# Attention scores as 32 by 64 row tiles, and a new bank map for the chunk loop

**Profiler page.** How to read it: one execution, slowest core, us unless ns; L and a number is a source line. 1 busy time by engine, 2 the same in 40 slices (tenths; PEclk the granted TensorE clock), 3 DMA queues, 4 the chain that set the end, 5 groups by cost and what they waited for, 6 DMA issues and landing times. The chain is left out here.

```text
span 2242.8 us, 34361 instructions
## 1 busy us (share of the span) xinstructions
PE 2150.2 (96%) x13619; PEld 1699.4 (76%) x13619; DVE 1196.8 (53%) x1838; ACT 714.9 (32%) x1096; POOL 518.7 (23%) x309
## 2 busy tenths in 40 slices
PE   7999999999999999977599999999999999999998
PEld 5777777777777777755378888888888888888886
DVE  6666666667666666677863344333344343443311
ACT  3233333233333333344333323222233222323221
POOL 2332333333323333331211202112111121111111
PEclk9999999999999999998699999999999999999999
DMA  6112222121122221211043314233132332233311
GB/s 211 40 39 76 76 75 76 42 73 58 57 76 75 75 66 49 75 39 57 1 141 94 94 48 113 56 75 94 44 106 56 84 94 50 91 74 75 75 19 19
DMA packets 65745, 159.16 MB, mean 71 GB/s; under 512 B 5564, under 2 KB 5948, under 8 KB 65692
## 3 DMA queue, kind: packets, MB, share of 16 engines
q1 hardware_dynamic: 51356, 124.93, 16.6%
q0 software_dynamic: 14336, 33.56, 8.4%
HBM read 107.09 MB, written 51.31 MB: 71 GB/s over the span
## 5 line engine op out<-in xcount | busy, mean ns | idle before, releaser
L53 PE MATMUL ps_e<-xgt_hi,w_hi 128*128 128x512 f32 x1024 | 404.4, 395 | 2.8 <-DVE xgt_lo L1403 2.8
L55 PE MATMUL ps_e<-xgt_hi,w_lo 128*128 128x512 f32 x1024 | 399.2, 390 | 0.0
L54 PE MATMUL ps_e<-xgt_lo,w_hi 128*128 128x512 f32 x1024 | 399.0, 390 | 0.0
L1423 DVE TENSOR_TENSOR hm<-ps_e,silu 128x512 f32<-128x512 f32 x128 | 88.5, 692 | 527.3 <-PE ps_e L55 526.6
L53 PEld LDWEIGHTS ps_e<-xgt_hi,w_hi 128*128 128x128 f32 x1024 | 192.4, 188 | 41.0 <-DVE xgt_lo L1403 3.0
L55 PEld LDWEIGHTS ps_e<-xgt_hi,w_lo 128*128 128x128 f32 x1024 | 192.5, 188 | 40.6
L54 PEld LDWEIGHTS ps_e<-xgt_lo,w_hi 128*128 128x128 f32 x1024 | 192.8, 188 | 38.0
L163 POOL DMA_INDIRECT x_in<-xn_rows,idx x64 | 74.7, 1167 | 617.9 <-issue 230.7
L53 PE MATMUL ps<-xt_hi,wqk_hi 128*128 128x512 f32 x512 | 212.2, 414 | 4.0 <-DVE xt_lo L874 4.0
L433 ACT ACTIVATE q_sb<-ps,qk_bias 128x512 f32<-128x512 f32 x64 | 44.0, 687 | 528.7 <-PE ps L55 528.7
L1293 ACT ACTIVATE h_hi<-hm 128x512 fp32r<-128x512 f32 x128 | 80.9, 632 | 392.5 <-DVE hm L1423 392.5
(11 more groups left out here) (167 smaller groups left out, 3787.0 us busy)
## 6 DMA issues: line engine op xcount, KB each, us to landing
xn<-in_w SPq DMA_DIRECT2D x48, 512.0 KB, 3.3
raw<-in_w SPq DMA_DIRECT2D x48, 512.0 KB, 3.3
xn_rows<-xn SPq DMA_DIRECT2D x16, 1024.0 KB, 5.2
x_res<-in_x SPq DMA_DIRECT2D x16, 1024.0 KB, 5.2
out_rows<-x_res SPq DMA_DIRECT2D x16, 1024.0 KB, 4.3
x_in<-in_x SPq DMA_DIRECT2D x15, 1024.0 KB, 7.8
x_res<-in_wqk SPq DMA_DIRECT2D x3, 512.0 KB, 6.3
x_in<-in_x SPq DMA_DIRECT2D x2, 512.0 KB, 3.8
```

Of the source, the lines that this page charges most:

```text
L53: nc.tensor.matmul(out, w_hi, x_hi, start=start, stop=False)
L54: nc.tensor.matmul(out, w_hi, x_lo, start=False, stop=False)
L55: return nc.tensor.matmul(out, w_lo, x_hi, start=False, stop=stop)
L1423: v.tensor_tensor(hm[:, m % 2, :], ps[:, 2 * (m % 2) + 1, :], silu[:, m % 2, :], ALU.mult).then_inc(hm_ready, 1)
```

**Timings so far.**

- time, median of 3 runs: 2242.33 us (2240.72 to 2243.92)
- time of the profiled execution: 2244.61 us
- span of that execution: 2242.8 us
- mean granted TensorE clock: 0.984
- TensorE (PE) busy: 2150.2 us, 96%
- VectorE (DVE) busy: 1196.8 us, 53%
- ScalarE (ACT) busy: 714.9 us, 32%
- GpSimd (POOL) busy: 518.7 us, 23%
- score matmuls (L601), whole span: 2048 records, 126.3 us busy, 387 ns each
- idle of TensorE ahead of them: 11.9 us

**Task.**

```python
# x: (2, 4096, 512), taken as windows of W = 64 tokens; H = 16 heads, hd = 32
qkv = xw @ qkv_w + qkv_b
attn = jnp.einsum('bnqhd,bnkhd->bnhqk', q, k) * scale
attn = attn + _rel_pos_bias(rel_bias, W)[None, None]
attn = jax.nn.softmax(attn, axis=-1)
out = jnp.einsum('bnhqk,bnkhd->bnqhd', attn, v)
return out @ proj_w + proj_b
# experts, on xn as (8192, 512); capacity 1024
scores = (x_flat @ Wg.T).T
top_vals, token_idx = jax.lax.top_k(scores, capacity)
token_w = jax.nn.softmax(top_vals, axis=-1)
xg = x_flat[token_idx]
h = silu(xg @ W1^T) * (xg @ W3^T)          # per expert
y = (h @ W2^T) * token_w[..., None]
out = zeros.at[token_idx].add(y)
# result
x = x + attention(layernorm(x)) + experts(layernorm(x))
```

**Modification.** The scores no longer use `k_diag`: K is copied once by ScalarE, with its bias, into `k_sb`, and each window and head has a matmul of its own, 32 rows of the array by 64 columns, with 64 moving columns. Four heads stand in four row groups and write four banks; even and odd windows write the two halves of the partitions. There are 32 score matmuls in a step where there were 16. The scale moves to the copy of Q (with Q's bias scaled once at the start), so the bias addition becomes one instruction over four banks. Since scores take four banks, each half full, the map of the banks, the waits that follow from it, and the place of the fourth step's scores (now behind the transposes of the next chunk) change too. The expert part is untouched.

```diff
-        k_diag = sb("k_diag", [P, T // W, G, W])
+        k_sb = sb("k_sb", [P, T])
...
-        QB, KB, SP, OT = 0, 1, 2, 4
-        V_BANK, P_BANK, X_BANK, G_BANK = (5, 6, 7, 5), (6, 7, 5, 6), (7, 5, 6, QB), 5
-        LAST_BANK = (6, 7, 6, 7)
-        SEARCH, TOTAL, POS_T, WGT_T = 5, 6, KB, QB
+        SP, OT, QB, KB = 0, 4, 5, 6
+        V_BANK, P_BANK, X_BANK, G_BANK = (7, 2, 3, KB), (7, 2, 3, 7), (OT, 7, QB, KB), 7
+        LAST_BANK = (2, 3, 2, 3)
+        SEARCH, TOTAL, POS_T, WGT_T = 7, 2, KB, QB
...
-                    act.wait_ge(s_mm, 2 * s)
-                nc.scalar.activation(q_sb[:, :], ps[:, QB, :], ACT.Identity, bias=qk_bias[:, g:g + 1]).then_inc(q_ready, 1)
+                    act.wait_ge(s_mm, s)
+                nc.scalar.activation(q_sb[:, :], ps[:, QB, :], ACT.Identity, bias=q_bias[:, g:g + 1], scale=SCALE).then_inc(q_ready, 1)
...
-            def k_part(s, g, both=False):
+            def k_part(s, g):
 
                 act.wait_ge(k_mm, s + 1)
-                for h in range(4 if both else 2):
-                    r = slice(HD * h, HD * (h + 1))
-                    i = nc.scalar.activation(k_diag[r, :, h, :], ps[r, KB, :].rearrange("p (w k) -> p w k", k=W),
-                                             ACT.Identity, bias=qk_bias[r, G + g:G + g + 1])
-                    if h == 1:
-                        i.then_inc(ka_ready, 1)
-                    if h == 3:
-                        i.then_inc(kb_ready, 1)
+                nc.scalar.activation(k_sb[:, :], ps[:, KB, :], ACT.Identity, bias=qk_bias[:, G + g:G + g + 1]).then_inc(k_ready, 1)
...
-                    if isinstance(c, int) and c == 1 and k == 0:
-                        pe.wait_ge(v_ready, TT)
-                    if k < 3 and (not isinstance(c, int) or c >= 2):
-                        pe.wait_ge(out_ready, TT * (c - 2) + k + 2)
-                    if k == 3 and (not isinstance(c, int) or c >= 1):
-                        pe.wait_ge(q_ready, G * c)
+                    if not isinstance(c, int) or c >= 1:
+                        if k == 0:
+                            pe.wait_ge(o_ready, G * (c - 1) + 1)
+                        elif k == 1 and (not isinstance(c, int) or c >= 2):
+                            pe.wait_ge(out_ready, TT * (c - 1))
+                        elif k == 2:
+                            pe.wait_ge(q_ready, G * c)
+                        elif k == 3:
+                            pe.wait_ge(k_ready, G * c)
...
-                pe.wait_ge(ka_ready, s + 1)
-                pe.wait_ge(kb_ready, s + 1)
+                pe.wait_ge(k_ready, s + 1)
                 if not isinstance(s, int) or s >= 2:
                     pe.wait_ge(pta_ready, s - 1)
                     pe.wait_ge(ptb_ready, s - 1)
-                for t in range(TT):
-                    for j in range(4):
-                        w = 2 * t + j // 2
-                        i = nc.tensor.matmul(ps[32 * j:32 * (j + 1), SP + t // 2, 256 * (t % 2):256 * (t % 2 + 1)],
-                                             q_sb[:, P * t + 32 * j:P * t + 32 * (j + 1)],
-                                             k_diag[:, w, :, :].rearrange("p h k -> p (h k)"), start=True, stop=True)
-                    if t % 2:
-                        i.then_inc(s_mm, 1)
-
-            def project_q(s, g):
+                for w in range(T // W):
+                    out = slice(W * (w % 2), W * (w % 2 + 1))
+                    rows = slice(W * w, W * (w + 1))
+                    for h in range(4):
+                        r = slice(HD * h, HD * (h + 1))
+                        i = nc.tensor.matmul(ps[out, SP + h, W * (w // 2):W * (w // 2 + 1)], q_sb[r, rows], k_sb[r, rows],
+                                             start=True, stop=True)
+                i.then_inc(s_mm, 1)
+
+            def project_q(s, g, c=None):
...
+                    if c is not None and k in (0, 3):
+                        pe.wait_ge(xt_ready, KC * c + max(k, 2) + 1)
...
-                    pe.wait_ge(s_ready, 2 * s + 4)
+                    pe.wait_ge(s_ready, s + 2)
...
                         pe.wait_ge(out_ready, TT * c)
+                    elif last:
+                        pe.wait_ge(v_ready, TT * (c + 2))
+                        pe.wait_ge(s_ready, G * (c + 1) + 2)
                     else:
-                        pe.wait_ge(v_ready, TT * (c + 2))
+                        pe.wait_ge(v_ready, TT * (c + 1) + 1)
+                elif t == 1 and not last:
+                    pe.wait_ge(s_ready, G * (c + 1) + 2)
...
             def chunk(c, first=False):
                 s = G * c
 
-                if not first:
-                    scores(s - 1)
                 if first:
                     pe.wait_ge(wg_in, 16)
                     gate(c)
                     pe.wait_ge(raw_lo, Q0_SPLIT)
-                pe.wait_ge(xt_ready, KC * (c + 1))
-                project_q(s, 0)
+                project_q(s, 0, c)
                 if not first:
                     probs_t(s - 2)
...
                 project_v(c, 2)
                 project_v(c, 3)
 
+                pe.wait_ge(v_ready, TT * c + 3)
                 scores(s + 1)
                 if not first:
                     for t in range(TT - 1):
                         project_out(c - 1, t)
                 project_q(s + 2, 2)
                 probs_t(s)
+                pe.wait_ge(v_ready, TT * (c + 1))
                 project_k(s + 2, 2)
-                pe.wait_ge(v_ready, TT * (c + 1))
                 pv(s, 0)
                 if not first:
                     project_out(c - 1, TT - 1)
 
+                    pe.wait_ge(out_ready, TT * (c - 1) + 3)
                 scores(s + 2)
                 project_q(s + 3, 3)
                 probs_t(s + 1)
                 project_k(s + 3, 3)
                 xt(c + 1)
+                scores(s + 3)
+                pe.wait_ge(xt_ready, KC * (c + 1) + 1)
                 pv(s + 1, 1)
...
-            def scale_and_bias(s, m):
-
-                for b in range(2):
-                    dve.wait_ge(s_mm, 2 * s + b + 1)
-                    if b == 0 and (not isinstance(s, int) or s >= 1):
-                        dve.wait_ge(exp_ready, s)
-                    nc.vector.scalar_tensor_tensor(
-                        s_sb[:, 2 * b:2 * b + 2, :, :].rearrange("p t h k -> p t (h k)"),
-                        ps[:, SP + b, :].rearrange("p (t n) -> p t n", t=2), SCALE,
-                        rel[:, 4 * m:4 * m + 4, :].rearrange("p h k -> p (h k)").unsqueeze(1).to_broadcast([P, 2, 4 * W]),
-                        ALU.mult, ALU.add).then_inc(s_ready, 1)
-                dve.wait_ge(s_ready, 2 * s + 2)
+            def add_bias(s, m):
+
+                dve.wait_ge(s_mm, s + 1)
+                if not isinstance(s, int) or s >= 1:
+                    dve.wait_ge(exp_ready, s)
+                nc.vector.tensor_tensor(
+                    s_sb[:, :, :, :].rearrange("p t h k -> p h t k"),
+                    ps[:, SP:SP + 4, 0:TT * W].rearrange("p h (t k) -> p h t k", k=W),
+                    rel[:, 4 * m:4 * m + 4, :].unsqueeze(2).to_broadcast([P, 4, TT, W]), ALU.add).then_inc(s_ready, 1)
+                dve.wait_ge(s_ready, s + 1)
...
-            def k_part(s, g):
-                dve.wait_ge(k_mm, s + 1)
-                for h in (2, 3):
-                    r = slice(HD * h, HD * (h + 1))
-                    i = nc.vector.tensor_scalar(k_diag[r, :, h, :], ps[r, KB, :].rearrange("p (w k) -> p w k", k=W),
-                                                qk_bias[r, G + g:G + g + 1], None, ALU.add)
-                i.then_inc(kb_ready, 1)
...
-                scale_and_bias(s + 2, 2)
+                add_bias(s + 2, 2)
                 probs_t_part(s + 1)
                 normaliser(s + 2)
-                k_part(s + 3, 3)
                 xt_lo_part(c + 1)
+                add_bias(s + 3, 3)
                 o_lo_part(s + 1, 1)
```

More of the change, by code:

```diff
@@ L184, in attention_block @@
         rel = sb("rel", [P, H, W])
-        qk_bias, v_bias, p_bias = sb("qk_bias", [P, 2 * G]), sb("v_bias", [P, C]), sb("p_bias", [P, C])
+        qk_bias, q_bias = sb("qk_bias", [P, 2 * G]), sb("q_bias", [P, G])
+        v_bias, p_bias = sb("v_bias", [P, C]), sb("p_bias", [P, C])
         ident, x_in, x_res, xn = lists.ident, lists.x_in, lists.x_res, lists.xn
@@ L245, in attention_block @@
         q_mm, k_mm, q_ready = sem("q_mm"), sem("k_mm"), sem("q_ready")
-        ka_ready, kb_ready = sem("ka_ready"), sem("kb_ready")
+        k_ready, q_bias_ready = sem("k_ready"), sem("q_bias_ready")
         v_mm, v_ready = sem("v_mm"), sem("v_ready")
@@ L348, in _ @@
             nc.gpsimd.memset(power[:, :], -0.5).then_inc(consts, 1)
-            nc.gpsimd.memset(k_diag[:, :, :, :], 0.0).then_inc(consts, 1)
             nc.gpsimd.memset(pt_diag[:, :, :, :], 0.0).then_inc(consts, 1)
@@ L360, in _ @@
             nc.gpsimd.iota(lists.iota_p[:, :], [[0, 1]], 0, 1, **wide).then_inc(consts, 1)
-            pool.wait_ge(consts, 10)
```

(42 more changed lines are left out.)

**After the run.** Change in run time: -2.9%.

The changed kernel takes 2175.73 us (median of 4, 2175.21 to 2176.44) against 2241.52 us for the kernel before, run beside it. The ratio is 0.9705, 95% interval 0.9689 to 0.9722: 65.8 us, about 3%, faster.

A forecast was written before the change was run, and what follows sets the result against it. The prediction took TensorE as the limit where the change acts. Score groups save 64 x 0.65 = 42 us, less 7 for a new wait and a little in the last chunk: 34 us, so 2208 us, range 2172 to 2250.

The forecast's parts named there:

- TensorE sets the end where the change acts: TensorE is the limit around the scores; time taken off it there comes off the end, unless a new wait appears.
- The score group: Scores on TensorE: 32 records in 1.87 us become 64 in 1.2 us, 0.65 us less for each of 64 groups, 42 us.
- The new wait of the second output projection on the bias addition: Second output projection of a chunk reuses a score bank, so waits for bias addition: 0.5 us in 15 chunks, 7 us.
- The strongest way to end slower: Each of 64 score records costs 32 ns, shape change adds 0.1 us: 2.15 us a group, 2260 us; chance of slower 0.20.

**Why the prediction was right in direction and half in size.**

The main cause of the gain is the score group. It fell from 1.87 us to 0.84 to 0.89 us on TensorE, which in the chunk loop has no slack: a chunk became 3.96 us shorter, of which the four score groups gave 4.10, the other terms nearly cancelling. Putting the same 32 matmuls of a group in an order in which neighbours share a row group, and with it a PSUM bank, took the group to 1.49 us and the kernel from 2175.73 to 2212.59 us. So heads side by side, each in a row group and bank of its own, make some 0.6 of the 1.0 us saved on a group, and the saving passes to the end; the other 0.4 came with the smaller matmuls, in either order.

- **TensorE sets the end where the change acts.** Right: its work in the loop was shortened and the time followed. What the 95 us less work on VectorE gave was not tested alone; in the chunk loop it can at most be part of the pauses told below.
- **The score group, forecast at 1.2 us from 1.87, 64 groups, 42 us.** The mechanism was right, and this term was mis-sized: it measured 0.84 to 0.89 us, so 1.0 us less for a group and about 64 us in all. The forecast took 32 ns a record at worst and 16 at best, and settled between them for fear of weight loads and shape changes. Measured were 13 ns, below the best case. Halving the moving columns to 32 took the group only to 0.79 us, so here the mean record hardly follows its columns any more; with neighbours in one row group and bank it costs 23 ns.

  The Trainium skill, TensorEngine Tiling (Array Packing), "Tiling Modes", says that different tiles can load weights and multiply in parallel. The step from 23 to 13 ns by order alone agrees with that.

  The Trainium skill, TensorEngine Tiling (Array Packing), "Instruction Overhead", gives each matmul some 60 cycles of overhead and lets one column cost as much as 60. That 32 columns take nearly what 64 take agrees with it in kind. In the estimate from that page, 60 cycles at 2.4 GHz are 25 ns. A score matmul of the program leaves two records here, so counted by matmuls 26 ns were measured with neighbours in four row groups and 47 ns with neighbours in one; counted by records it is 13 and 23 ns.
- **The new wait of the second output projection on the bias addition, forecast at 0.5 us in 15 chunks, 7 us.** Right in kind, too large. It shows in the run of 48 matmuls behind the second step's scores, whose mean spacing is 236.9 ns where the spacing elsewhere is 233.2; 46 spacings by the difference are 0.17 us a chunk, some 2.5 us in all. With the score matmuls in the order that takes 1.49 us a group, it is gone (233.3 ns). The VectorE timeline of the changed kernel shows why it was so small, the last V copy, four normalisations, and the addition:

```profile
638.86 0.69 DVE L928 TENSOR_TENSOR v_sb<-ps,v_bias 128x512 f32<-128x512 f32 x1 [2.11 <-PE ps L55]
639.47 1.91 DVE L874 TENSOR_SCALAR xn<-x_in,mv,rstd 128x512 f32<-128x512 f32 x4
641.29 1.22 DVE L894 TENSOR_TENSOR s_sb<-ps,rel 128x1024 f32<-128x1024 f32 x1
```

The three take 3.65 us (638.86 to 642.51) where 4.2 were reckoned: the four normalisations overlap to 1.91 us, and the addition as one instruction takes 1.22 us, less than two halves of 0.68. TensorE comes to the second projection at about 642.50 and its first matmul there starts at 642.57; the next follows 0.33 us later instead of 0.23, which is the rest of the 0.17.

- **The pauses ahead of the scores and of Q's projection.** Left out of the sum. They were 0.70 us in the chunk looked at (0.15 and 0.26 ahead of score groups, 0.29 ahead of Q) and are gone, some 10 us in 14 chunks. Whether the new order of the steps or the lighter VectorE took them away was not tested.
- **Matmuls that the change doesn't touch cost what they cost.** Taken for granted, and wrong by about 12 us on the other side. The small new tile for Q's scaled bias moved the operands of the projections, and a full-array matmul of 512 columns went from 227.5 to 233 ns. An unused 16-byte tile put into the kernel before at the same place cost it 10.9 us (2252.28 us); the changed kernel with all shared tiles at their old addresses took 2163.64 us instead of 2175.73.

So 34 us were forecast and 65.8 came: the score term fell short by some 22 us, the wait was too dear by 5, the pauses were worth some 10 more than nothing, and the first and last chunk gave some 5 more than two chunks' share; of that about 12 were given back by the placement. It was luck that the result lay within the stated range of 2172 to 2250 us: the slower placement was not foreseen and worked against the other terms, and without it the same instructions took 2163.64 us. The strongest way to end slower that was named, 32 ns for each of twice as many records, did not come about; its nearest was 23 ns, with neighbours in one row group, and even there the kernel took 2212.59 us, less than before.

What stays open is which property of the addresses matters. With 32 bytes put ahead of the operands the V projections start every 233 ns, with 128 bytes (in the changed kernel, its new tile widened; the tiles behind K's copy then lie 6016 bytes forward of their old place) every 232.4; only the old addresses gave 227.3. Whether it is the start of one operand, or where the two operands lie against each other, was not tried. Nor was it settled whether the 12 to 13 ns of a record are its issue or its weight load, or whether it is the row groups or the banks of neighbours that take it from 23 to 13 ns: the one order that was tried changed both.

**What to carry to other kernels.**

Matmuls with 32 contraction rows were cheap here only when neighbours in the program stood in different row groups and wrote different banks: order them so. Once they are as short as 64 moving columns, price a group by its records and not by its moving columns. When TensorE is the limit, read the start-to-start spacing of matmuls that a change should not touch: a small tile added in the middle of the allocations can move the operands behind it and give back a part of the gain, here 12 of 78 us; put new small tiles last, or keep the old addresses.

**What the runs showed of the hardware.**

A full-array fp32r matmul of 512 columns starts every 227 ns or every 233 ns on TensorE at the same granted clock (1.00 in the stretch from 100 to 900 us in both kernels), depending on where its operands lie in SBUF. An unused tile that shifts the operands by 32 bytes cost 10.9 us over 3072 such matmuls, 3.5 ns each. That is less than 6 ns each for three reasons: the kernel before reaches its 227 ns only some matmuls after a change of tile shape, its output projections start every 229 ns, and 0.21 us a chunk came back from pauses.

In a group of 64 records of fp32 matmuls on 32 by 64 tiles with 64 moving columns, a record costs 13 ns on average with neighbours in four row groups and banks, 23 ns with neighbours in one, and 12.3 ns in the four with half the moving columns. The single records start as little as 6 to 7 ns apart.
